# Second expert layer: from all experts on all tokens to tiles of tokens sorted by expert, one burst between the attentions and one inside the second

**Profile.** One profiled execution on the slowest core, in us unless ns is written; L12 is line 12 of the kernel. 1 busy time (PEld: TensorE's weight loads), 2 busy tenths in 40 slices (PEclk: granted clock), 3 DMA queues, 4 the chain that ended last, 5 costly groups with the idle time before them and its releaser, 6 DMA issues.

```text
span 515.7 us, 8334 instructions
## 1 busy us (share of the span) xinstructions
PE 451.4 (88%) x2867; PEld 301.7 (58%) x2867; DVE 301.9 (59%) x847; ACT 268.8 (52%) x484; POOL 124.2 (24%) x154
## 2 busy tenths in 40 slices
PE   6748999889978999999999898999999987879970
PEld 6747889776433443434898675344434434769960
DVE  4731676537688888854363478888887851312223
ACT  4443356466445766678454534657576682125530
POOL 8571001300618311000000020111021023513461
PEclk9986999999999999999999999999999999899995
DMA  8774244301920100000000310321171000040003
GB/s 306 302 245 146 79 147 144 114 21 32 337 52 22 49 17 8 1 1 1 1 1 0 123 48 15 120 53 29 31 276 67 0 12 19 9 110 8 15 20 124
DMA packets 28321, 40.05 MB, mean 78 GB/s; under 512 B 3877, under 2 KB 19872, under 8 KB 27768
## 3 DMA queue, kind: packets, MB, share of 16 engines
q1 hardware_dynamic: 26088, 35.54, 20.9%
q0 software_dynamic: 2192, 3.97, 2.5%
HBM read 27.40 MB, written 13.39 MB: 79 GB/s over the span
## 4 chain that ended last, share of the span: by engine, by line
PE 57%; issue 18%; DVE 12%; ACT 6%; another core or an unknown queue 3%; DMA 2%; DVEq 0%; SPq 0%; POOLq 0%; POOL 0%; ACTq 0%
PE PS L532 9%; DVE mx L1391 7%; PE PS L566 7%; PE PS L806 5%; PE PS L705 5%; PE PS L846 3%; PE PS L427 3%; PE PS L837 3%; PE PS L551 3%; PE PS L713 3%; PE PS L696 3%; PE PS L680 1%; PE PS L682 1%; PE PS L681 1%
## 5 line engine op out<-in xcount | busy, mean ns | idle before, releaser
L1391 DVE TENSOR_REDUCE mx<-PS 128x1 f32<-128x512 f32 x256 | 161.4, 683 | 38.9 <-PE PS L532 36.8
L532 PE MATMUL PS<-Kp,Qs 128*128 128x512 f32 x256 | 97.2, 452 | 9.1 <-DVE mx L1391 5.3
L532 PEld LDWEIGHTS PS<-Kp,Qs 128*128 128x128 f32 x256 | 42.1, 187 | 75.5 <-issue 40.6
L984 ACT ACTIVATE wb<-PS 128x1024 f32<-128x1024 f32 x64 | 61.9, 1024 | 28.2 <-PE PS L551 28.2
L984 ACT ACTIVATE wc_late<-PS 128x1024 f32<-128x1024 f32 x64 | 62.0, 1021 | 27.6 <-PE PS L551 27.2
L1757 POOL CAST Kp<-Ks 32x512 fp32r<-32x512 f32 x48 | 29.1, 607 | 134.3 <-PE PS L551 87.8
L1099 ACT ACTIVATE work<-PS,late 128x160 f32<-128x160 f32 x64 | 19.9, 399 | 33.1 <-PE PS L837 32.0
L551 PE MATMUL PS<-Qm,Kp 32*128 32x512 f32 x256 | 34.9, 495 | 2.5 <-ACT Qm L974 1.0
L566 PE MATMUL PS<-wb,v_c 128*16 128x512 f32 x256 | 33.6, 597 | 1.2 <-issue 1.2
L1298 DVE SCALAR_TENSOR_TENSOR x_tok<-PS,cw,x_tok 128x128 f32<-128x128 f32 x64 | 18.0, 344 | 27.9 <-PE PS L806 27.9
L566 PE MATMUL PS<-wc_late,v_c 128*16 128x512 f32 x256 | 33.7, 597 | 0.0
(11 more groups left out here) (287 smaller groups left out, 737.8 us busy)
## 6 DMA issues: line engine op xcount, KB each, us to landing
wa<-wa_dram SPq DMA_DIRECT2D x8, 514.0 KB, 9.2
wa<-wc_dram SPq DMA_DIRECT2D x2, 2048.0 KB
wc_late<-wc_dram SPq DMA_DIRECT2D x2, 2048.0 KB, 11.0
wb<-wb_dram SPq DMA_DIRECT2D x8, 256.0 KB
y_pairs<-work SPq DMA_DIRECT2D x28, 64.0 KB
late<-late_dram SPq DMA_DIRECT2D x1, 1508.0 KB
Ks<-k_parts SPq DMA_DIRECT2D x28, 48.0 KB
Qs<-q_parts SPq DMA_DIRECT2D x28, 48.0 KB
```

Of the source, the lines that this page charges most:

```text
L532: filled(mm(p, Qs[:, G % 3, qt * P:(qt + 1) * P], Kp[:, G % 3, j, :], start=True, stop=True), (L, "max", G, qt, j))
L984: A(E4[L][:, 2 * (i % 2) + jp, :, :], p, ACT.Exp, scale=float(HD[L]) ** -0.5).then_inc(taken[f"s{jp}"], 1)
L1391: V.reduce_max(mx[:, G % 2, qt, j:j + 1], p, AX.X).then_inc(taken[filled_at[key][0]], 1)
```

**Timings so far.**

- time, median of 3: 512.99 us
- profiled execution: its own time, its span: 517.64 us, 515.7 us
- mean granted clock of TensorE: 0.973
- busy share of the span: PE, DVE, ACT, POOL: 88%, 59%, 52%, 24%
- first attention loop, first score matmul: 132.9 us
- layer B, first matmul of its first item: 241.3 us
- second attention loop, first score matmul: 316.5 us
- second attention loop, last score matmul: 424.0 us

**Computes.**

```python
mla_out = ao @ o_w + o_b                                   # 2 x 512 x 128
probs = jax.nn.softmax(mla_out @ router_w + router_b, axis=-1)   # 8 experts
topw, topi = jax.lax.top_k(probs, 2)
topw = topw / (topw.sum(-1, keepdims=True) + 1e-08)
combine = jnp.sum(jax.nn.one_hot(topi, E, dtype=probs.dtype) * topw[..., None], axis=-2)
h1 = jnp.einsum('bsd,edf->ebsf', mla_out, w1) + b1[:, None, None, :]   # 128 -> 256
h1 = jax.nn.gelu(h1, approximate=False)
h2 = jnp.einsum('ebsf,efd->ebsd', h1, w2) + b2[:, None, None, :]       # 256 -> 128
moe_out = jnp.einsum('bse,ebsd->bsd', combine, h2)
return hs + 0.3 * moe_out
```

**Modification.** Layer B is computed as layer A is: per batch the two chosen experts of each token give a place in a list of 15 tiles of 128 rows (`NTB`), GpSimd scatters the rows of `mla_out` to that list in DRAM, the tiles are loaded, transposed and taken through the one expert of each tile (2 matmuls, 2 Gelus and 2 matmuls of 128 columns, in a ring of 6 weight copies), the results are stored and gathered back by GpSimd, and `sum_b` adds them. The 15 tiles of batch 0 run in `FILL`, which takes the place of the dense items; those of batch 1 run ahead of step 4 of the second loop (`BURST`). The high and low parts of weights and activations are gone.

```diff
+NTB = 2 * TPB + EB - 1
+RINGB = 6
+BURST = (32, 4)
+MOVED = 20
@@ jobs between the steps (first loop, second loop)
+                        {6: [("sum_b", 1, 0)], 7: [("cT", 1)], 9: [("stackQ", 4)]})[L].get(i, []) \
...
+                   {0: [("gates_b", 1)], 1: [("vsum", 0), ("ring", NTB), ("ring", NTB + 1)],
+                    2: [("weightsT", 1), ("ring", NTB + 2), ("ring", NTB + 3)],
+                    3: [("bias", 1), ("ring", NTB + 4), ("ring", NTB + 5)],
+                    6: [("sum_b", 1, 1)], 7: [("qk", 1, 0)], 8: [("qk", 1, 1)], 9: [("stackK", 4)],
+                    11: [("tanh", 1)], 12: [("coh", 1)], 14: [("v", 1)], 15: [("vsum", 1)]})[L].get(i, [])
+            mid = NG * TPB
+            out += ({mid + 2: [("aoT", 0)], mid + 3: [("proj", 0)], mid + 4: [("mrow", 0), ("logits", 0)],
+                     mid + 5: [("count_a", 2)], mid + 7: [("gates_b", 0)], mid + 8: [("ring", 0), ("ring", 1)],
+                     mid + 9: [("ring", 2), ("ring", 3)], mid + 10: [("ring", 4), ("ring", 5)],
+                     mid + 13: [("weightsT", 0)], mid + 14: [("bias", 0)]},
...
@@ between the loops
+        FILL = [(0, "turn", NGB - 1), (0, "sorted", 0), (0, "aoT", 1), (0, "proj", 1), (0, "mrow", 1), (0, "logits", 1), (0, "warm", 12),
+                (1, "sum_b", 0, None), (1, "cT", 0), (0, "warm", 4), (1, "qk", 0, 0), (0, "count_a", 3), (1, "qk", 0, 1),
+                (0, "warm", 6), (1, "stackK", 0), (1, "stackK2", 0), (1, "stackQ", 0), (1, "v", 0), (1, "max", 0, 0), (1, "max", 0, 1),
+                (1, "stackK", 1), (1, "stackK2", 1), (1, "max", 1, 0), (1, "max", 1, 1), (1, "stackQ", 1), (1, "tanh", 0),
+                (1, "max", 2, 0), (1, "max", 2, 1), (1, "stackK", 2), (1, "max", 3, 0), (1, "max", 3, 1), (1, "stackQ", 2),
+                (1, "place", 0), (1, "max", TPB, 0), (1, "coh", 0), (1, "maxT", 0), (1, "max", TPB, 1)]
@@ TensorE
+            def b_h1(m):
...
+                for c in range(2):
+                    last = mm(p[:, c * P:(c + 1) * P], w[:, c * P:(c + 1) * P], xTb[:, xp_at(g, i), :], start=True, stop=True)
+            def b_out(m):
...
+                for k in range(2):
+                    o = MB + k * P
+                    last = mm(p[:, 0:P], h1_a[:, m % 3, k, :], w[:, o:o + P], start=(k == 0), stop=(k == 1))
+            def sorted_b(b):
+                for q in (0, 1):
+                    xp(2 + b, q)
+                for n in range(NTB + 2):
+                    if n >= 2:
+                        b_out(b * NTB + n - 2)
+                    if n in XP_AT:
+                        xp(2 + b, XP_AT[n])
+                    if n < NTB:
+                        b_h1(b * NTB + n)
@@ ScalarE
+                for c in range(2):
+                    last = A(h1_a[:, m % 3, c, :], p[:, c * P:(c + 1) * P], ACT.Gelu, bias=w[:, 2 * MB + c:2 * MB + c + 1])
@@ VectorE
+            def ring_b(m, e):
+                if m >= RINGB:
+                    wait_full(dve, ("b2", m - RINGB))
+                V.tensor_copy(wb_ring[:, m % RINGB, :], wb[:, bass.ds(e, 1), :].rearrange("p a n -> p (a n)")
+                              ).then_inc(ring_set, 1)
+            def sorted_b(b):
+                for n in range(NTB):
...
+                    p, s = wait_full(dve, ("b2", m)), sum(NTA) + m
+                    dve.wait_ge(y_out[s % YRING], 16 * (s // YRING))
+                    V.tensor_copy(y_a[:, s % YRING, :], p[:, 0:P]).then_inc(taken[filled_at["b2", m][0]], 1)
+                    if more:
+                        ring_b(m + RINGB, following)
+            def sum_b(b, part):
+                dve.wait_ge(y_got[2 + b], 16 * 2 * TPB)
...
+                        last = V.scalar_tensor_tensor(x1[:, T, :], back_b[b][:, t, k, :], ga[:, k, T:T + 1], x1[:, T, :],
+                                                      ALU.mult, ALU.add)
@@ SyncE: stores of the results
+                    wait_taken(sp, ("b2", m))
+                    sp.dma_start(y_put_d[2 + b][i * P:(i + 1) * P, :], y_a[:, s % YRING, :]).then_inc(y_out[s % YRING], 16)
@@ GpSimd
-            for e in range(EB):
-                nc.gpsimd.tensor_copy(wb_high[e], wb[:, e, 0:MB]).then_inc(wb_high_set, 1)
...
+            def rows_out(b):
+                pool.wait_ge(put_a_ready, 2 + b + 1)
+                wait_taken(pool, ("mrow", b))
...
+                for t in range(TPB):
+                    for k in range(2):
+                        pool.indirect_dma_start(out=x_put_d[2 + b],
...
+            def results_back(b):
+                for r in range(YRING):
+                    pool.wait_ge(y_out[r], 16 * len(range(r, sum(NTG[:2 + b + 1]), YRING)))
+                for t in range(b * TPB, (b + 1) * TPB):
+                    rows_back(2 + b, t)
+
+            rows_out(0)
+            results_back(0)
+            rows_out(1)
+            pool.wait_ge(x_put[3], 16 * 2 * TPB)
+            place_keys(1, [2, 3])
+            results_back(1)
```

More of the change, by code:

```diff
@@ L45 @@
 FI = 0.3 * 0.7
-ON_CHIP = ((0, 0), (0, 1), (0, 2), (0, 4), (1, 0))
-SELECT = ((0, 0), (0, 1), (0, 2), (1, 0))
+ON_CHIP = tuple((L, G) for L in range(2) for G in (0, 1, 2, 4))
+NSEL = 3
+WB = 4 * MB // 2 + 2
+NTB = 2 * TPB + EB - 1
+NTG = NTA + (NTB, NTB)
+RINGB = 6
+BURST = (32, 4)
+MOVED = 20
 EARLY = [("wg", EA), ("rms", 1), ("gg", EA), ("cond_rep", B * P), ("wg_b", EA), ("gg_b", EA),
@@ L144, in build @@
         wa_ring = f32_at["wc_late"][:, 0:RING * WA].rearrange("p (r n) -> p r n", r=RING)
+        wa_space = f32_at["wa"][:, :]
+        wb_ring = wa_space[:, 0:RINGB * WB].rearrange("p (r n) -> p r n", r=RINGB)
+        xp_b = [wa_space[:, RINGB * WB + b * NTB * D:RINGB * WB + (b + 1) * NTB * D].rearrange("p (t d) -> p t d", d=D)
+                for b in range(B)]
+        at_back = RINGB * WB + 2 * NTB * D
+        back_b = [yT.rearrange("p (t k d) -> p t k d", k=2, d=D),
+                  wa_space[:, at_back:at_back + 8 * D].rearrange("p (t k d) -> p t k d", k=2, d=D)]
+        xTb = work[:, 0:1024].rearrange("p (i s) -> p i s", i=8)
+        mla_rows = work[:, 2304:2816].rearrange("p (t d) -> p t d", d=D)
         xp0 = f32_at["wc_late"][:, RING * WA:RING * WA + NTA[0] * D].rearrange("p (t d) -> p t d", d=D)
@@ L156, in build, with sort_space @@
         Ks = sb("Ks", [P, 2, S])
[L157 to L163, removed]
+        def sort_space(g):
+            t = cT if g < 2 else work[:, 1024:1536]
+            return (t[:, 0:32].rearrange("p (e t) -> p e t", e=EA), t[:, 32:40], t[:, 40:48],
+                    t[:, 64:128].rearrange("p (e f) -> p e f", e=EA), t[:, 128:160].rearrange("p (t e) -> p t e", t=TPB),
+                    t[:, 160:224].rearrange("p (k t e) -> p k t e", k=2, t=TPB), t[0:1, 224:232], t[0:1, 232:248],
+                    t[0:1, 256:384].rearrange("p (i e) -> p i e", e=EA))
         Qs = sb("Qs", [P, 3, S], F32R)
@@ L168, in build, with exps_at @@
         E4 = [t[:, 0:4 * 2 * S].rearrange("p (a b c) -> p a b c", a=4, b=2) for t in (f32_at["wc_late"], f32_at["wb"])]
[L171 to L174, removed]
+        def exps_at(L, i):
+            return E4[L == 1 and i >= MOVED]
         xp1 = [t.bitcast(F32).rearrange("p (t d) -> p t d", d=D) for t in (kH[:, :], kL[:, :], Qm[:, 0, :], Qm[:, 1, :])]
         def xp_tok(g, q):
-            n = min(4 * q + 4, NTA[g]) - 4 * q
-            return xp0[:, 4 * q:4 * q + n, :] if g == 0 else xp1[q][:, 0:n, :]
+            n = min(4 * q + 4, NTG[g]) - 4 * q
+            return xp1[q][:, 0:n, :] if g == 1 else (xp0 if g == 0 else xp_b[g - 2])[:, 4 * q:4 * q + n, :]
         rden = sb("rden", [P, TPB, HPG])
@@ L301, in build @@
         LOADED = [(L, G) for L in range(2) for G in range(NGB) if (L, G) not in ON_CHIP]
-        PLACED = sorted(LOADED + [(0, 4)])
+        PLACED = sorted(LOADED + [(0, 4), (1, 2), (1, 4)])
         def queries_at(L, G):
@@ L601, in y_, with mrow @@
                     filled(last, ("y", b))
+                def mrow(b):
+                    wait_taken(pe, ("mla", b))
+                    transposes(("mrow", b), spot("m0"), [mlaT[:, (b * TPB + t) * P:(b * TPB + t + 1) * P] for t in range(TPB)])
                 def logits(b):
@@ L640, in main @@
                     for i in range(STEPS):
+                        if i == BURST[L]:
+                            for jp in range(2):
+                                wait_taken(pe, (L, "s", i - 1, jp))
+                            sorted_b(L)
                         scores(i, 0)
@@ L675, in _ @@
             pe.wait_ge(xT_in, 16)
[L677 to L683, removed]
             def a_h1(n):
@@ L727, in xp, with fill_warm @@
                 pe.wait_ge(xp_in[g][q], 16)
-                transposes(("xp", g, q), "mi", [xp_tok(g, q)[:, t, :] for t in range(min(4 * q + 4, NTA[g]) - 4 * q)])
+                transposes(("xp", g, q), spot("mi"),
+                           [xp_tok(g, q)[:, t, :] for t in range(min(4 * q + 4, NTG[g]) - 4 * q)])
+            def b_h1(m):
+                g, i = 2 + m // NTB, m % NTB
```

(129 more changed lines are left out.)

250 lines of the change are left out of this document (125 added, 125 removed).

**Forecast.** TensorE was taken as the limit between the loops. Terms -15 + 13 + 1.5 + 4 + 3 + 2 gave +8.5 us, of which idle VectorE time might take up half: 517 us forecast, range 502 to 532.

**Outcome.** The edit cost 8.8% of the run time.

The changed kernel takes 561.06 us, the median of 10 executions (557.65 to 569.38), beside 518.04 us for the kernel before (511.95 to 523.59, 10 executions): a ratio of 1.0879, 95% interval 1.0827 to 1.0931. It is 8.8% slower; the prediction was 517 us, no change beyond 2%. The profiled execution took 557.53 us, with a span of 555.6 us and a granted clock of 0.942 (before: 515.7 us, 0.973).

A forecast was written before the change was run, and what follows sets the result against it.

The forecast's parts named there:

- burst 13: Second loop: batch 1's burst of 15 tiles, with its head and tail, was to add 13 us.
- table switch 1.5: Second loop: ScalarE's switch between Gelu and exponential for batch 1's burst was to add 1.5 us.
- 4 more for idle VectorE time: Both loops: idle VectorE time might take up half of the +8.5 us sum.
- A tile costs TensorE 0.46 us: Bursts: four matmuls of 128 columns take 0.46 us, so 30 sorted tiles cost TensorE 14 us.
- Second loop starts 15 us earlier (301 us): Between the loops: less matmul work lets the second loop start near 301 rather than 316.5, 15 us gained.
- The return trip: After batch 0's burst: last store lands in 2 us, eight gathers follow at 1.15 us each, landing 2 us later.
- 4 us of stall for batch 1's results: Second loop: results return 13 us after the burst, the sum is asked for 6.7 us later; with slack, 4 us stall.
- 3 and 2 us for the small jobs in the loops: Sum, gates and ring copies moved into the second loop cost 3 us, their likes in the first 2 us.
- The strongest way to lose, 531 us by the ring of stores,: Bursts bound by the store ring at 1.2 us a tile, 7 us more each; slower by over 2% had chance 0.33.

**Why the prediction was wrong.**

**The outcome's main cause.** The change moves half of layer B's matmul work, and its routing, out of the stretch between the attention loops, where TensorE was busy 72.8 of 77.7 us, into two loops where it was busy 94% and 96% of the time; there it adds at least its own length to the time. The second attention loop alone took 145.5 us instead of 107.6, 37.9 of the 39.9 us by which the two profiled spans differ. With batch 1's burst (its 15 tiles in a row) and their return from DRAM left out the loop took 126.1 us, so they cost at least 19.4; taking the small jobs out of the loop as well brought it to 114.6, up to 11.5 less. The first loop took 116.7 us for 105.9, and the stretch between the loops, where 15 us were to be gained, gave 5.6. The last 7.0 us of the second loop are not explained. Against the forecast's terms, the second loop took 37.9 us more where 21.5 had been added up (burst 13, table switch 1.5, stall 4, small jobs 3), the first loop 10.8 where 2 had been, and the stretch between them gave back 5.6 where 15 had been; the forecast then took off 4 more for idle VectorE time, but no run shows such a saving.

**A tile costs TensorE 0.46 us: wrong, and the first step that failed.** The prediction took a row of the chain of waits, "x4, 0.46 us", for four matmuls; the source line behind it issues two. Each matmul on plain f32 operands has two records in this profile: the dense `b_out` issues 8 matmuls per item (4 token tiles by 2 halves; the kernel's description gave 16, the count of records) and its row says x16 and 1.78 us. A matmul of 128 columns thus took 0.22 us and a tile of four 0.9 us, or 0.97 with the transposes between. The forecast's pace, 0.75 us a tile for all engines together, was below that, which is some 3 of the 6 us by which each burst was too short: from first transpose to last copy the bursts took 19 us, not 13. The other 3 are head and tail (the first result matmul came 4.2 us after the first transpose of batch 0's burst). With half of the matmuls of each tile left out, batch 1's burst took 13.7 us instead of 16.9 between its first and last matmul, which shows that TensorE set the pace. The Trainium skill, page "FP8 and Floating Point Precision", section "TensorE Precision Notes", says that a true f32 product takes four passes through the array. By that rule 128 columns take, as an estimate, 512 cycles or 0.213 us at 2.4 GHz; the trace agrees, with 0.22 us.

**Second loop starts 15 us earlier (301 us): wrong; only the stretch between the loops became shorter.** It shrank by 5.6 us, and the loop began at 318, 1.5 us later than before the change. The burst was 6 us longer than forecast, and the preparation of the second attention, from its first query and key matmul to its first score matmul, took 29.6 us instead of some 27. The first loop also ended 7.1 us later. The return trip was right: 14.1 us from the copy of the last result to the sum, 13.5 forecast. With the sum not waiting for the gathered rows the stretch between the loops fell from 72.1 to 66.4 us.

**4 us of stall for batch 1's results: too much for that wait, and it hid another.** In the changed kernel step 8 comes late, and the chain of waits puts it down to the gathers. But without the wait for them steps 4 to 7 fell only from 22.8 to 20.5 us and the second loop from 145.5 to 144.1. Behind that wait stands another: the sum is queued on VectorE behind maxima, and TensorE, in program order, stands at the transposes that need it. With the burst left out, putting the sum ahead of the loop brought steps 4 to 7 from 23.4 to 18.6 us; but steps 0 to 3 grew by 4.3, and the clock had changed in both, so the price of this second wait is not shown.

**3 and 2 us for the small jobs in the loops, half of it perhaps hidden in VectorE's idle time: the step that failed worst in kind.** VectorE was idle 20% to 23% of the loops before, but not at the moment that mattered. Small operations placed ahead of the maxima (VectorE's reductions over results in PSUM, whose banks TensorE needs again) delay them, and TensorE stops. In the changed kernel, from the timeline of the first loop (start us, us, engine, line, operation):

```profile
216.84 0.28 DVE L1231 TENSOR_TENSOR work<-work,early 1x128 f32<-1x128 f32 x1
...
217.47 0.16 DVE L1234 TENSOR_SCALAR work<-work 1x16 f32<-1x16 f32 x1
...
219.01 1.01 PE L546 MATMUL PS<-Kp,Qs 128*128 128x512 f32 x2 [1.34 <-DVE mx L1445]
...
222.84 1.91 PE L580 MATMUL PS<-wc_late,v_c 128*16 128x512 f32 x8
```

The routing's small operations run from 214.8 to 217.8 us; TensorE waits 1.34 us for a maximum behind them, and a little later the four value matmuls of a step (eight records) take 1.91 us where the same four took 1.05 at full clock. The windows show both:

```profile
215.00:220.00 5.00, 2.97 (x19) 1.07 (x19) 4.55 (x24) 1.54 (x2) 2.05 (x2) 1.00 0.05 15
220.00:225.00 5.00, 4.80 (x21) 2.22 (x21) 2.46 (x5) 2.65 (x4) 3.81 (x4) 0.66 0.16 52
```

Moving these operations, six copies of weights and the scatters that follow them out of the loop shortened those six steps from 24.0 to 19.4 us, and the loop by 3.9 of the 10.8 us that it had grown. In the second loop the jobs with their waits cost up to 11.5 us where 3 had been counted.

**No term for the clock.** Before the change the granted clock was 1.00 through both loops and the stretch between them; after it, 0.97 in the first loop, 0.86 between the loops and 0.85 in steps 4 to 7. The forecast priced idle time once, as its own length. The price behind it is seen in the loops, where TensorE is the limit (1.91 us for 1.05 above). Between them it was small as far as tested: more filler matmuls raised the clock there from 0.76 to 0.89 and shortened the preparation of the second attention from 29.6 to 28.4 us, though from 300 to 312 us the clock stayed at 0.72.

**The strongest way to lose, 531 us by the ring of stores,** named the wrong mechanism and too small a time. The bursts were indeed longer by 6 us each, near its 7, but about half of this is TensorE's own matmuls and the rest head and tail; in the burst's chain of waits no tile waits for a store.

**What to carry to other kernels.**

Count matmuls in the source before pricing one from a profile row: here a matmul on plain f32 operands is two records, and one misread row hid some 3 us of each burst. In a loop where in-order engines hand work to each other, price a small job by where it stands in its engine's queue and who waits behind it, not by that engine's idle share. When dense work is replaced by less, sorted work, ask where its return trip (14 us here) and its bursts fall and what the engines have to do there; count the stretch that loses the work and the one that takes it up separately.

**What the runs showed of the hardware.**

A TensorE that had waited about 2 of 5 us in the loop was found at a granted clock of 0.66 in the next 5 us; at the low level (1.2 GHz) a group of four 512-column value matmuls took 1.91 us, at the high one (2.4 GHz) 1.05. The Trainium skill, page "TensorE: Matmul & The Clock Gate", section "What's actually happening", gives these as the two states of the clock, set by how busy the engine has been; the trace agrees, with 1.91 us beside 1.05.

A matmul on plain f32 operands leaves two records, one on fp32r operands one, although the profile calls both f32: the score matmuls of the two loops, on fp32r operands, are 256 in the source and 256 records, and the 60 first matmuls of the sorted tiles are 120 records.

GpSimd's gathers of 128 rows each started every 1.30 us, though each is shown busy for 1.00 us, and the last landed 2.48 us after its start: eight gathers cost 12.6 us of the 14.1 from the last copy to the sum. A store of results took 1.51 us to land in one profile and 3.59 in another, at the same place.

A table load of ScalarE (1.28 us) stood at the head of each burst, and TensorE stood idle 1.25 us there for the first Gelu.
